# The keys' low part against the high queries alone, two heads in two halves of the array's rows

### What does this kernel compute?

```python
x = x + attn(layernorm(x)); x = x + ffn(layernorm(x))      # x: (8, 512, 128)
# attn: 16 heads, DIM_HEAD 64, one k and one v for all heads
q = apply_rope(pos, (x @ Wq).reshape(b, n, 16, 64).transpose(0, 2, 1, 3)) * scale
k, v = split(x @ Wkv); k = apply_rope(pos, k)
sim = jnp.einsum('bhid,bjd->bhij', q, k)
sim = jnp.where(causal, neg, sim)
attn = jax.nn.softmax(sim, axis=-1)
out = jnp.einsum('bhij,bjd->bhid', attn, v) @ Wo
```

### Which lines change?

In the rounds of the second half the product with `k_lo` leaves the loop in which both products take all 128 rows of `q_split`. A second loop over the two heads follows: it multiplies `k_lo` by the 64 rows of the head that hold the high queries, rows 0 to 63 for head 0 and rows 64 to 127 for head 1, and adds to the same bank as before. The product of the low queries with the low keys is no longer formed there. The first half's rounds stay as they were.

```diff
                     nc.tensor.matmul(out, q, k_hi[:, 0:seen_keys(i)], start=h == 0 or not together, stop=False,
                                      skip_group_check=True)
-                    nc.tensor.matmul(out, q, k_lo[:, 0:seen_keys(i)], start=False, stop=False,
-                                     skip_group_check=True)
+                    if together:
+                        nc.tensor.matmul(out, q, k_lo[:, 0:seen_keys(i)], start=False, stop=False,
+                                         skip_group_check=True)
+                if not together:
+                    for h in range(2):
+                        rows = slice(h * DH, (h + 1) * DH)
+                        nc.tensor.matmul(scores(n)[:, h, 0:seen_keys(i)], q_split[r % 2][rows, h, s * P:(s + 1) * P],
+                                         k_lo[rows, 0:seen_keys(i)], start=False, stop=False, skip_group_check=True)
```

### Where does the old version spend its time?

The page is one execution under the profiler, slowest core; times in us unless marked ns, Lnnn a source line. Parts: engine busy times, 40 slices in busy tenths (PEclk is TensorE's granted clock), DMA queues, the critical chain, the costliest instruction groups (busy, mean ns, idle before and its releaser), DMA issues. The chain is left out here.

```text
span 149.4 us, 2903 instructions; the slowest of 8 cores (145.9 to 149.4 us)
## 1 busy us (share of the span) xinstructions
PE 136.5 (91%) x1008; PEld 114.7 (77%) x1008; DVE 105.9 (71%) x259; ACT 91.8 (61%) x245; POOL 54.7 (37%) x84
## 2 busy tenths in 40 slices
PE   5786487999999999999999999999999989999993
PEld 5665476779798777886787678768789878899892
DVE  0879748787886967858794568658818999938921
ACT  3027077796969778889658778588722762228500
POOL 3318810504126080080129700003705570839700
PEclk9999659999999999999999999999999999999999
DMA  3999700000000000000000000000000000000011
GB/s 104 212 264 270 239 0 4 2 2 0 4 0 0 0 0 2 4 0 0 4 2 0 0 0 4 2 0 0 4 0 0 0 4 0 0 0 4 0 37 37
DMA packets 5311, 4.52 MB, mean 30 GB/s; under 512 B 816, under 2 KB 4272, under 8 KB 5296
## 3 DMA queue, kind: packets, MB, share of 16 engines
q1 hardware_dynamic: 4608, 3.94, 9.4%
q10 hardware_dynamic: 688, 0.39, 1.0%
HBM read 4.07 MB, written 0.26 MB: 29 GB/s over the span
## 5 line engine op out<-in xcount | busy, mean ns | idle before, releaser
L814 ACT ACTIVATE probs<-psum,neg_max 128x128 f32<-128x128 f32 (+3 forms) x64 | 33.1, 524 | 14.8 <-DVE neg_max L517 14.8
L517 DVE TENSOR_REDUCE neg_max<-psum 128x2 f32<-128x256 f32 (+3 forms) x32 | 26.4, 824 | 18.2 <-PE psum L1025 12.3
L1014 PE MATMUL psum<-k_hi,q_split 128*128 128x256 f32 (+2 forms) x64 | 24.4, 389 | 3.3 <-DVE q_split L472 2.5
L824 ACT ACTIVATE probs_T<-psum 128x256 f32<-128x256 f32 (+3 forms) x32 | 22.5, 704 | 5.1 <-PE psum L1040 4.9
L1040 PE MATMUL psum<-ident,probs 128*128 128x128 f32 x160 | 23.1, 275 | 0.6 <-ACT probs_T L824 0.6
L1016 PE MATMUL psum<-k_lo,q_split 128*128 128x256 f32 (+2 forms) x64 | 21.1, 337 | 0.0
L1076 PE MATMUL psum<-probs_T,v 128*64 128x256 f32 (+1 forms) x192 | 20.8, 352 | 0.0
L1040 PEld LDWEIGHTS psum<-ident,probs 128*128 128x128 f32 x160 | 18.4, 142 | 1.9 <-issue 1.2
L302 POOL TENSOR_TENSOR q_rot<-q_cos,q_sin 128x256 f32<-128x256 f32 x6 | 5.0, 841 | 38.5 <-DVE q_sin L462 38.5
L1076 PEld LDWEIGHTS psum<-probs_T,v 128*64 128x64 f32 x192 | 12.4, 136 | 7.3 <-issue 2.7
L1014 PEld LDWEIGHTS psum<-k_hi,q_split 128*128 128x128 f32 x64 | 13.2, 206 | 6.1 <-issue 4.5
(11 more groups left out here) (179 smaller groups left out, 315.2 us busy)
## 6 DMA issues: line engine op xcount, KB each, us to landing
rope_k<-in_rope_k SPq DMA_DIRECT2D x1, 512.0 KB, 6.3
wo<-in_wo SPq DMA_DIRECT2D x1, 512.0 KB, 8.0
wq<-in_wq SPq DMA_DIRECT2D x1, 256.0 KB, 6.6
w_gate<-in_w_gate SPq DMA_DIRECT2D x1, 256.0 KB, 5.7
w_up<-in_w_up SPq DMA_DIRECT2D x1, 256.0 KB, 6.1
b_gate<-in_b_gate SPq DMA_DIRECT2D x1, 256.0 KB, 6.2
b_up<-in_b_up SPq DMA_DIRECT2D x1, 256.0 KB, 5.8
w_down<-in_w_down SPq DMA_DIRECT2D x1, 256.0 KB, 6.0
```

The lines of the kernel that those rows point to most:

```text
L517: nc.vector.tensor_reduce(out=neg_max[:, s, :], in_=scores(n)[:, :, 0:(i + 1) * P], op=ALU.max, axis=AX.X, negate=True).then_inc(max_ready, 1)
L814: nc.scalar.activation(probs[s][:, h, 0:(i + 1) * P], scores(n)[:, h, 0:(i + 1) * P], ACT.Exp, bias=neg_max[:, s, h:h + 1], accum_out=row_ ...
L824: nc.scalar.activation(probs_T[r % 2][:, 2 * p:2 * p + 2, 0:i + 1, l * P:(l + 1) * P], turned(m).rearrange("p h (j q) -> p h j q", q=P), A ...
L1014: nc.tensor.matmul(out, q, k_hi[:, 0:seen_keys(i)], start=h == 0 or not together, stop=False, skip_group_check=True)
```

### What were the times without the change?

| | |
|---|---|
| time, 3 runs | 150.38 us median (149.77 to 150.99) |
| the profiled execution's own time | 151.09 us |
| its span on the slowest core | 149.4 us (cores 145.9 to 149.4) |
| PE busy | 136.5 us (91%), 1008 products |
| PEld busy | 114.7 us (77%), 1008 loads |
| DVE / ACT / POOL busy | 105.9 / 91.8 / 54.7 us |
| L1014 PE, x64 | 24.4 us busy, mean 389 ns |
| L1016 PE, x64 | 21.1 us busy, mean 337 ns |
| granted clock, mean of the core | 0.976 |

### Did it help?

Slower: a run takes 0.71% more time than it did.

The changed kernel took 151.82 us (median of 10 runs) against 151.12 us for the kernel before (10 runs side by side). The ratio is 1.0071, with a 95% interval from 1.0037 to 1.0104: slower by 0.7%, about 1.07 us. The medians include two disturbed runs before and one after; the ratio leaves them out.

The account below looks back on a forecast made before the run. TensorE was taken to bound the second half of attention: 3.4 us saved by overlap, 2.4 returned by layout switches, net about 1 us, some 0.6 reaching the end, giving 149.8 us, range 147.8 to 151.9.

Parts of the forecast that it names:

- TensorE sets the pace in this stage: Second half of attention, roughly 58 to 102 us: TensorE waits for another engine only 0.6 us in 42 us.
- fewer rows alone save nothing: Low-part products: a product costs its columns, about 0.18 us over 384 keys and 0.24 over 512, whatever its rows.
- two heads in two halves of the rows run side by side: Second-half low products: the heads overlap, saving 0.18 or 0.24 us a step, 3.4 us over 16 steps.
- The sign it was taken from: Mixing of values, two heads in different column halves: 0.10 us a record against 0.27 in the query projection.
- changing the array's layout costs 0.15 us a step: Each second-half step: entering about 0.1 us, leaving and weights not loaded ahead another 0.05; 2.4 us over 16 steps.
- the 0.05 us: Each second-half step: estimated cost of leaving the layout and of low-query weights no longer loaded behind the product before.
- The sum, 1 us off TensorE and 0.6 us off the end: Second half: 3.4 us saved, 2.4 returned, net about 1 us less; the softmax chain takes part, some 0.6 reaches the end.
- The strongest way to the other side: Each switch empties the array and exposes a weight load: 0.3 us a step, 4.8 against 3.4 saved, kernel about 151.8 us.

### Why was the prediction wrong?

**That TensorE sets the pace in this stage: right.** Between 60 and 102 us of the changed kernel it waited for no other engine, and 1.4 us of added work on it moved the end by 1.07 us. The stage is longer than the forecast had it, though: the first of the sixteen scores starts at 49.17 us, not near 58. The forecast let 0.6 of 1 us reach the end; of the 1.4 us that were added, 0.87 lengthened the stretch from the first of these scores to the last. Part of the rest went into idle time of TensorE, which was 0.94 us in this stretch before and 0.54 after.

**That fewer rows alone save nothing: right.** With 64 rows for both heads but in the same half of the array, a low product still held the engine for its columns (0.17 us over 384 keys, 0.23 over 512), and the kernel took 154.14 us, 2.05% more than before.

**That two heads in two halves of the rows run side by side, saving 0.18 us over 384 keys and 0.24 over 512: right.** Taking the overlap away, with both heads in the same half, lengthened the pair by 0.17 and 0.23 us, 3.2 us over 16 steps, where 3.4 was forecast. The sign it was taken from, the mixing of values at 0.10 us a record against 0.27 in the query projection, set a distance of starts against a record's length. By starts the projection's last three records of 256 columns stand 0.22 us apart, and so do the mixing's pairs of such records, which is two for the price of one all the same. This agrees with the Trainium skill, page "TensorEngine Tiling (Array Packing)", section "Tiling Modes", by which different tiles of the array can load and multiply in parallel.

**That changing the array's layout costs 0.15 us a step: this is the step that failed.** The forecast had 0.1 for going in and an estimate of 0.05 for coming out and for weights no longer loaded ahead. With the two low products of a score replaced by a single one of 8 columns, a score took 0.27 us longer with 64 rows than with 128, and the kernel 149.75 us against 148.25. Of that, 0.09 us was the way in, so that part was read well from the mixing of values. The way out and the load cost 0.17 us, more than three times the estimate. With both heads in the same half of the rows, where the two products stand apart, the trace shows the parts: 0.09 us of waiting before the first load, 0.11 us for that load, which no product covers, and 0.09 us of waiting behind the last product. In the changed kernel, with two products in the pair, the cost is 0.28 to 0.29 us a step: over 384 keys a score grew by 0.11 us against the same order in 128 rows although 0.17 was saved, over 512 keys by 0.06 although 0.23 was saved.

No row stood behind the 0.05 us, but the trace before had some. These are the end of a mixing of values and the score behind it:

```profile
73.85 0.39 PE L1076 MATMUL psum<-probs_T,v 128*64 128x128 f32 x4
73.96 0.28 PE L1076 MATMUL psum<-probs_T,v 128*64 128x128 f32 x2
74.17 0.44 PE L1014 MATMUL psum<-k_hi,q_split 128*128 128x384 f32 x1
```

The first row takes in the last four records of the mixing and the second row the last two of these, so two pairs of records of 128 columns start at 73.85 and 73.96, 0.11 us apart. The score starts 0.20 us after the second pair, so leaving the mixing's layout costs 0.09 us, as entering it does. The load is the part that these rows hide: the score's first product is slow (0.33 us to the next start over 512 keys), but it is as slow (0.32) behind transposes, where the layout does not change.

**The sum, 1 us off TensorE and 0.6 us off the end: wrong in sign for that reason.** The main cause of the measured loss is the switch of layout: 16 times some 0.28 us, 4.6 us, against 3.2 us saved by the overlap, so 1.4 us more for TensorE, and 1.07 us at the end (ratio 1.0071, 1.0037 to 1.0104). The 0.28 is what the scores grew by plus what the overlap saved; the parts read from the loads, 0.29 us, and the short product's 0.27 confirm it from other rows. The order of the products has no part in it: with the new order but all 128 rows, the scores kept their old lengths (0.798 and 1.027 us, against 0.796 and 1.027) and the kernel took 0.9972 of the time before. The Trainium skill, "TensorEngine Tiling (Array Packing)", "Tiling Modes", says that changing the tiling mode drains TensorE; the trace agrees in so far as TensorE starts neither a load nor a product for 0.09 us on either side of the visit, though the columns before are through. That it empties in that time is what the Trainium skill has; no run here shows it.

**The strongest way to the other side was what happened.** It named 0.3 us a step, 4.8 us against 3.4 saved, and as its parts a wait and an exposed weight load; measured were 0.28 to 0.29, 4.6 us against 3.2. Its 151.8 us is close to the 151.82 measured only in part by merit: it counted from 150.38 us and let all of its 1.4 us reach the end, where the kernel before took 151.12 us in the runs beside it and 1.07 us reached the end. The rest is luck.

### What carries over to other kernels?

Putting two small products side by side in the array pays only where the columns saved outweigh one visit to the other layout: here a visit costs about 0.28 us and a pair of 384 to 512 columns saves 0.17 to 0.23 us, so by these numbers each visit would need to hold two such pairs or more. That is an estimate; no run put two pairs into one visit. Price going in, coming out and the exposed load apart, each from the distance of two starts less what the columns between them need. Ask first what the whole step is worth: with all but 8 columns of the low products left out, the kernel gained only 2.8 us, less than half of the 6.1 us that left TensorE.

### What did the runs show of the hardware?

- The switch costs nearly the same at 384 and 512 columns of the products around it: 0.266 and 0.263 us a score between the 64-row and the 128-row form of a short product.
- A visit to the 64-row layout has three parts, by the starts of loads and products: 0.09 us in which nothing starts though the columns before are through, 0.11 us for a first load that no product covers, and 0.09 us in which nothing starts behind the last product. Inside the visit, a second load in the same half of the rows ran behind the product before it.
- A product of 8 columns with 128 rows, with its own weight load of 0.19 us, cost a score only 0.03 us, as the load ran behind the product before it. The same product with 64 rows began together with its load.
- A weight load of 64 rows and 128 columns takes about as long as one of 128 rows, 0.18 against 0.19 us.
- Loading one head's weights, then the other's, then both again is no dearer than using each twice in a row (0.798 and 1.027 us a score against 0.796 and 1.027): in both orders there are as many loads as products.
